# Routing stage of a macaron block: logits and Sinkhorn rounds in one block, expert sums on TensorE, two half-batches in turn

**Profiler page.** One profiled execution on the slowest core, in us unless ns is written; L12 is line 12 of the kernel. 1 busy time (PEld: TensorE's weight loads), 2 busy tenths in 40 slices (PEclk: granted clock), 3 DMA queues, 4 the chain that ended last, 5 costly groups with the idle time before them and its releaser, 6 DMA issues. The chain is left out here.

```text
span 3867.2 us, 27624 instructions
## 1 busy us (share of the span) xinstructions
PE 2728.7 (71%) x8204; PEld 1465.5 (38%) x8204; DVE 3147.4 (81%) x2562; ACT 2131.2 (55%) x2282; POOL 1277.2 (33%) x896
## 2 busy tenths in 40 slices
PE   8300288799889889989989978987896691016553
PEld 4200143346345445444534634543442450014442
DVE  5799239999999999999999999999999467972222
ACT  5300257876887787688687687678666171001111
POOL 0000336344344534634624534440110100006665
PEclk9655689999999999999999999999998895558766
DMA  6200437778778868877877777876775561015667
GB/s 257 109 3 0 136 75 163 178 167 166 171 160 173 193 140 177 182 155 161 182 163 170 159 175 170 171 171 122 146 135 115 117 258 46 0 47 172 219 215 239
DMA packets 146914, 576.14 MB, mean 149 GB/s; under 512 B 22192, under 2 KB 73968, under 8 KB 99952
## 3 DMA queue, kind: packets, MB, share of 16 engines
q0 software_dynamic: 77568, 402.71, 50.2%
q1 hardware_dynamic: 69232, 172.11, 12.2%
HBM read 154.72 MB, written 117.51 MB: 70 GB/s over the span
## 5 line engine op out<-in xcount | busy, mean ns | idle before, releaser
L1035 DVE TENSOR_TENSOR_SCAN state<-state,drive 128x2048 f32<-128x2048 f32 x512 | 2220.9, 4406 | 76.2 <-ACT state L1200 76.2
L1200 ACT ACTIVATE state<-delta,neg_a 128x2048 f32<-128x2048 f32 x512 | 1019.9, 2002 | 276.9 <-DMA state<-state 188.9
L1371 PE MATMUL ps_states<-state,ident 128*128 128x512 f32 x1800 | 903.2, 649 | 169.4 <-DMA state<-state 169.1
L931 POOL DMA_DIRECT2D state<-state x256 | 232.7, 911 | 1292.1 <-DVE state L1035 1281.4
L1371 PEld LDWEIGHTS ps_states<-state,ident 128*128 128x128 f32 x1800 | 364.5, 209 | 613.3 <-issue 401.9
L1307 PE MATMUL ps_proj<-x1t,w_in 128*128 128x512 f32 x1024 | 500.2, 625 | 72.4 <-ACT conv_in L1116 54.9
L1323 PE MATMUL ps_proj<-conv_in,tap 128*128 128x512 f32 x1024 | 456.9, 594 | 0.8 <-ACT conv_in L1116 0.5
L879 POOL DMA_INDIRECT picked<-normed_rows,slot_now x128 | 368.6, 2880 | 254.0 <-DVE gate_now L973 187.7
L895 POOL DMA_INDIRECT x<-routed_rows,row_now x128 | 330.2, 2580 | 155.1 <-issue 64.6
L1307 PEld LDWEIGHTS ps_proj<-x1t,w_in 128*128 128x128 f32 x1024 | 195.7, 197 | 339.4 <-issue 235.7
L1323 PEld LDWEIGHTS ps_proj<-conv_in,tap 128*128 128x128 f32 x1024 | 191.7, 189 | 245.7 <-issue 245.0
(11 more groups left out here) (255 smaller groups left out, 3252.0 us busy)
## 6 DMA issues: line engine op xcount, KB each, us to landing
state<-state POOLq DMA_DIRECT2D x256, 1024.0 KB, 7.7
delta<-xc POOLq DMA_DIRECT2D x24, 1024.0 KB, 11.9
normed_rows<-rows_in SPq DMA_DIRECT2D x8, 2048.0 KB, 7.4
expert<-in_experts SPq DMA_DIRECT2D x64, 256.0 KB
routed_rows<-routed SPq DMA_DIRECT2D x128, 128.0 KB
x<-in_x POOLq DMA_DIRECT2D x16, 1024.0 KB, 10.9
x_rows<-x SPq DMA_DIRECT2D x16, 1024.0 KB, 7.8
x_rows<-rows_out POOLq DMA_DIRECT2D x64, 256.0 KB, 8.7
```

Source lines behind the costliest of these rows:

```text
L931: nc.gpsimd.dma_start(out=state[held(q)][:], in_=state[held(q - 1)][:], accum_op=ALU.add).then_inc(pair_landed(b, q // 2)[0], 16)
L1035: nc.vector.tensor_tensor_scan(state[held(q)][:], state[held(q)][:], drive[j % 2][:], 0.0, ALU.mult, ALU.add).then_inc(state_ready, 1)
L1200: nc.scalar.activation(state[held(q)][:], delta[j % 2][:], ACT.Exp, scale=g.neg_a[:, j, n:n + 1]).then_inc(decay_ready, 1)
L1371: mm = nc.tensor.matmul(ps_sum[c][:], g.ident[:], state[held(q)][:, c * CH:(c + 1) * CH], start=(opening and n == 1), stop=(n == N - 1))
```

**Old kernel.**

| what | before |
|---|---|
| time of the kernel, median of 3 | 3874.86 us |
| time of the profiled execution | 3868.75 us |
| span of the profile | 3867.2 us |
| VectorE busy, over the span | 3147.4 us (81%) |
| TensorE busy, over the span | 2728.7 us (71%) |
| ScalarE busy, over the span | 2131.2 us (55%) |
| GpSimd busy, over the span | 1277.2 us (33%) |
| mean granted TensorE clock | 0.854 of full speed |

**Computes.**

```python
gate_logits = einsum('bnd,de->bne', layernorm(x), gate_w)   # 8 batches, 2048 tokens, 8 experts
t = log(clip(gate_logits, 1e-6))
for _ in range(8):                                          # Sinkhorn
    t = t - logsumexp(t, axis=tokens)
    t = t - logsumexp(t, axis=experts)
gates = exp(t)
vals, idx = top_k(swapaxes(gates, -1, -2), 2048 // 8)       # 256 tokens for each expert and batch
...                                                         # gather rows, expert matmul, scale, scatter
x = x + 0.5 * ffn(ln(x)); x = x + mixer(ln(x)); x = x + 0.5 * ffn(ln(x))
```

**Modification.** Both calls of `route` change in the same way. The Sinkhorn rounds move into the block of the logits. The weighted sum over the tokens of each expert becomes 16 accumulated matmuls, whose stationary operand is the token scale (4 columns, one for each batch of the half) and whose moving operand is the gates (32 columns); the 4 by 32 result is inverted, masked to the batch's own entries, and spread over the 128 partitions by one more matmul. The eight batches are taken as two halves of four, in turn. The half-rows are now split by tile of tokens (tiles 0 to 7 and 8 to 15) instead of by partition, so that one turn of a 128 by 128 tile gives both halves; three small VectorE operations in `top_stage` rebuild the token's number.

```diff
@@ route
-        probs = sb("probs", [P, T, NB, E])
+        rows = ctx.enter_context(nc.sbuf_tensor(f"gate_rows_{tag}", [P, NT // 2], F32))
         with ExitStack() as c1:
-            logits_stage(nc, g, x_in, xn_out, probs, tag, c1)
-        with ExitStack() as c1:
-            rows = sinkhorn_stage(nc, g, probs, tag, ctx, c1)
+            gates_stage(nc, g, x_in, xn_out, rows, tag, c1)
@@ gates_stage, was logits_stage
+    H = 2
+    HB = NB // H
...
+    def copy_rows(engine_copy, eng, i):
+        eng.wait_ge(rows_turned, 2 * (i + 1))
+        engine_copy(rows[:].rearrange("r (p t) -> r t p", t=T // 2)[:, 2 * i:2 * i + 2, :],
+                    ps_rows[i][:, 0:2 * P].rearrange("r (t p) -> r t p", p=P))
...
@@ VectorE
+        def scale_of_experts(h, i):
+            dve.wait_ge(sums_done[h], i + 1)
+            nc.vector.reciprocal(inverse[h][:], ps_sum[h]).then_inc(inverse_done[h], 1)
+            dve.wait_ge(inverse_done[h], i + 1)
+            nc.vector.tensor_tensor(expert_scale[h][:].rearrange("q b e -> q (b e)"), inverse[h][:],
+                                    own[:].rearrange("q b e -> q (b e)"), ALU.mult).then_inc(expert_done[h], 1)
+
+        def sums_of_tokens(h, i):
+            part = slice(h * HB, (h + 1) * HB)
+            dve.wait_ge(scale_spread[h], i + 1)
+            nc.vector.tensor_tensor(scaled_p[:, :, part, :].rearrange("p t b e -> p t (b e)"),
+                                    probs[:, :, part, :].rearrange("p t b e -> p t (b e)"),
+                                    ps_scale[h].unsqueeze(1).to_broadcast([P, T, HB * E]), ALU.mult
+                                    ).then_inc(token_scaled[h], 1)
+            dve.wait_ge(token_scaled[h], i + 1)
+            nc.vector.tensor_reduce(token_sum[:, :, part], scaled_p[:, :, part, :], AX.X, ALU.add).then_inc(sums_ready, 1)
+
+        def scale_of_tokens(h, i):
+            part = slice(h * HB, (h + 1) * HB)
+            dve.wait_ge(sums_ready, H * i + h + 1)
+            nc.vector.reciprocal(r[:, :, part], token_sum[:, :, part]).then_inc(r_done[h], 1)
+
+        scale_of_experts(0, 0)
+        for i in range(ITERS):
+            for h in range(H):
+                sums_of_tokens(h, i)
+                if h + 1 < H:
+                    scale_of_experts(h + 1, i)
+                elif i + 1 < ITERS:
+                    scale_of_experts(0, i + 1)
+                scale_of_tokens(h, i)
+        for k in range(2):
+            half = slice(k * T // 2, (k + 1) * T // 2)
+            nc.vector.tensor_tensor(gates[:, :, k, :, :], scaled_p[:, half, :, :],
+                                    r[:, half, :].unsqueeze(3).to_broadcast([P, T // 2, NB, E]), ALU.mult
+                                    ).then_inc(gates_done, 1)
+        for i in range(0, T // 4, 2):
+            copy_rows(nc.vector.tensor_copy, dve, i)
@@ ScalarE, after its last row
+        for i in range(1, T // 4, 2):
+            copy_rows(nc.scalar.copy, act, i)
@@ TensorE
+        def sums_of_experts(h, i):
+            pe.wait_ge(r_done[h], i + 1)
+            for t in range(T):
+                mm = nc.tensor.matmul(ps_sum[h], r[:, t, h * HB:(h + 1) * HB],
+                                      probs[:, t, h * HB:(h + 1) * HB, :].rearrange("p b e -> p (b e)"),
+                                      start=(t == 0), stop=(t == T - 1))
+            mm.then_inc(sums_done[h], 1)
+
+        def spread_scale(h, i):
+            pe.wait_ge(expert_done[h], i + 1)
+            nc.tensor.matmul(ps_scale[h], g.ones[0:HB, :], expert_scale[h][:].rearrange("q b e -> q (b e)"),
+                             start=True, stop=True).then_inc(scale_spread[h], 1)
+
+        sums_of_experts(0, 0)
+        for i in range(ITERS):
+            for h in range(H):
+                spread_scale(h, i)
+                if h + 1 < H:
+                    sums_of_experts(h + 1, i)
+                elif i + 1 < ITERS:
+                    sums_of_experts(0, i + 1)
+        pe.wait_ge(gates_done, 2)
+        for t in range(T // 2):
+            nc.tensor.transpose(ps_rows[t // 2][:, t % 2 * P:(t % 2 + 1) * P],
+                                gates[:, t, :, :, :].rearrange("p k b e -> p (k b e)"), g.ident[:]).then_inc(rows_turned, 1)
@@ sinkhorn_stage goes; its end was
-        for i in range(4):
-            dve.wait_ge(turned, 4 * (i + 1))
-            for h, half in ((1, second), (0, rows)):
-                nc.vector.tensor_copy(half[0:R, :].rearrange("r (p t) -> r t p", t=T)[:, 4 * i:4 * i + 4, :],
-                                      ps_rows[i][0:R, :].rearrange("r (t p) -> r t p", p=P)[:, :, h * HP:(h + 1) * HP]
-                                      ).then_inc(copied, 1)
...
-        sp.dma_start(rows[R:P, :], second[:]).then_inc(half_moved, 16)
@@ top_stage
+        nc.vector.tensor_scalar(idx_hi[:], idx[:], 3, 4, ALU.logical_shift_right, ALU.logical_shift_left).then_inc(indexed, 1)
+        nc.vector.tensor_scalar(idx_lo[:], idx[:], T // 2 - 1, None, ALU.bitwise_and).then_inc(indexed, 1)
+        dve.wait_ge(indexed, M // 8 + 2)
+        nc.vector.tensor_tensor(idx[:], idx_hi[:], idx_lo[:], ALU.bitwise_or).then_inc(indexed, 1)
+        dve.wait_ge(indexed, M // 8 + 3)
         nc.vector.tensor_copy(idx_f[:], idx[:]).then_inc(idx_conv, 1)
...
-        merge(nc.vector.tensor_scalar(merged_i[1][:], ps_mirror[0:R, M:2 * M], float(NT // 2), None, ALU.add))
+        merge(nc.vector.tensor_scalar(merged_i[1][:], ps_mirror[0:R, M:2 * M], float(T // 2), None, ALU.add))
```

More of the change, by code:

```diff
@@ L158, in route, with gates_stage @@
         nc.all_engine_barrier()
-def logits_stage(nc, g, x_in, xn_out, probs, tag, ctx):
+def gates_stage(nc, g, x_in, xn_out, rows, tag, ctx):
     def sb(name, shape, dt=F32):
@@ L193, in logits_stage @@
     row_out = [sem(f"row_out{u}") for u in range(U)]
+    H = 2
+    HB = NB // H
+    probs = sb("probs", [P, T, NB, E])
+    r = sb("token_scale", [P, T, NB])
+    token_sum = sb("token_sum", [P, T, NB])
+    scaled_p = sb("scaled_probs", [P, T, NB, E])
+    gates = sb("gates", [P, T // 2, 2, NB, E])
+    own = sb("own_batch", [HB, HB, E])
+    expert_scale = [sb(f"expert_scale{h}", [HB, HB, E]) for h in range(H)]
+    inverse = [sb(f"inverse{h}", [HB, HB * E]) for h in range(H)]
+    inverse_done = [sem(f"inverse_done{h}") for h in range(H)]
+    ps_sum = [ps_logit[h][0:HB, 0:HB * E] for h in range(H)]
+    ps_scale = [ps_logit[H + h][:, 0:HB * E] for h in range(H)]
+    ps_rows = ps_turn
+    own_made, probs_ready, sums_ready, gates_done, rows_turned = (
+        sem(n) for n in ("own_made", "probs_ready", "sums_ready", "gates_done", "rows_turned"))
+    r_done, sums_done, expert_done, scale_spread, token_scaled = (
+        [sem(f"{n}{h}") for h in range(H)] for n in ("token_scale_done", "expert_sums_done", "expert_scale_done",
+                                                     "scale_spread", "token_scaled"))
     eps_set, summed, wide_set, stats_done, moments_done, std_done, rstd_done, shift_done = (
@@ L204, in landed, with _ @@
         return (first_in[t // TP], 16) if b == 0 else (row_in[b % U], (b // U + (b % U > 0)) * 16)
+    @block.gpsimd
+    def _(pool):
+        nc.gpsimd.memset(own[:], 0.0).then_inc(own_made, 1)
+        pool.wait_ge(own_made, 1)
+        nc.gpsimd.affine_select(out=own[:], in_=own[:], compare_op=ALU.not_equal, fill=1.0,
+                                base=0, pattern=[[1, HB], [0, E]], channel_multiplier=-1).then_inc(own_made, 1)
     @block.sync
@@ L236, in _ @@
         nc.vector.memset(eps[:], LN_EPS).then_inc(eps_set, 1)
+        for h in range(H):
+            nc.vector.memset(r[:, :, h * HB:(h + 1) * HB], 1.0).then_inc(r_done[h], 1)
         nc.vector.memset(wide[:], 0.0).then_inc(wide_set, 1)
@@ L273, in _ @@
         flat = probs[:].rearrange("p t b e -> p (t b e)")
-        nc.vector.tensor_scalar(flat, flat, CLIP, None, ALU.max)
+        nc.vector.tensor_scalar(flat, flat, CLIP, None, ALU.max).then_inc(probs_ready, 1)
+        def scale_of_experts(h, i):
[4 more added lines that the diff above has]
+                                    own[:].rearrange("q b e -> q (b e)"), ALU.mult).then_inc(expert_done[h], 1)
@@ new lines, in scale_of_tokens @@
+        def scale_of_tokens(h, i):
+            part = slice(h * HB, (h + 1) * HB)
+            dve.wait_ge(sums_ready, H * i + h + 1)
+            nc.vector.reciprocal(r[:, :, part], token_sum[:, :, part]).then_inc(r_done[h], 1)
+        dve.wait_ge(probs_ready, 1)
+        dve.wait_ge(own_made, 2)
+        scale_of_experts(0, 0)
[7 more added lines that the diff above has]
+                scale_of_tokens(h, i)
@@ new lines, in _ @@
+        for h in range(H):
+            dve.wait_ge(r_done[h], ITERS + 1)
+        for k in range(2):
[5 more added lines that the diff above has]
+            copy_rows(nc.vector.tensor_copy, dve, i)
@@ L350, in _ @@
                                 logit_rows[:, t * P:(t + 1) * P], g.ident[0:R, 0:R]).then_inc(logits_turned, 1)
[L353 to L383, removed]
```

(18 more changed lines are left out.)

**Effect.** The edit saved 1.6% of the run time.

| what | before | after |
|---|---|---|
| time, median (runs) | 3876.55 us (4) | 3814.77 us (4) |
| lowest and highest | 3873.5, 3882.03 | 3813.29, 3821.82 |
| profiled execution, its span | 3868.75, 3867.2 us | 3821.82, 3820.3 us |
| VectorE busy over the span | 3147.4 us | 3107.9 us |
| TensorE busy over the span | 2728.7 us | 2787.8 us |

The ratio is 0.9842, with a 95% interval of 0.9825 to 0.9858: 61.8 us less by the medians, and between 55 and 68 us by the interval. Of the seven later executions of the kernel before that the experiments are compared with, one took 12789.84 us and counts in no ratio.

The account below looks back on a forecast made before the run. Each route was taken as a serial chain on VectorE. Net 14.5 us outside the rounds and 6.5 us inside were summed to 21 to 23 us a route, 45 us for both, hence 3829 us, range 3803 to 3858.

Parts of the forecast that it names:

- The wait between logits and rounds: Between logits and rounds, VectorE's 11.16 us idle in each route goes, since rounds no longer wait for the last row stores.
- The end of the rounds and the index operations: After the rounds, fewer turns and copies and a plain barrier save some 4.5 us a route; index operations add about 1.2.
- The rounds: Sinkhorn rounds, weighted multiplication and reduction moved to TensorE: 7.2 us a round against 8.0, 6.5 us saved in eight rounds.
- The time of the sums: TensorE's sums in each half of a round: 16 float32 matmuls, 32 passes, estimated at 1.8 to 3.3 us.
- The pass: One pass of TensorE's sums in the rounds: estimated 45 ns at full clock and 90 ns at half.
- The clock: TensorE's clock in the rounds: expected between half and full, as TensorE is busy over half the time; half-period 3.6 us.
- a full clock: Case of the rounds with TensorE's clock staying full: half-period 3.1 us, kernel about 3815 us.
- 14.5 and 6.5 us a route: Net 14.5 us saved outside the rounds and 6.5 us inside the eight rounds, for each route.
- the alternation: In the rounds, TensorE's sums take turns with VectorE's work; about 1.3 us follows before the other half's sums can start.
- The way to the other side: Rival in the rounds: clock stays 1.2 GHz, pass 130 ns, round 11.6 us, kernel 3904 us; slower given 0.04.

**Why the prediction was right, and where a term was mis-sized.**

The measured outcome was 3876.55 us before and 3814.77 us after, 61.8 us less. The forecast was 3829 us, 45 us less, with a range of 3803 to 3858 us; the time fell inside it.

**The main cause.** Each of the two routes is a serial chain on VectorE, and three pieces of it went. First, VectorE no longer waits for the last row stores before the first round. It had stood idle for 11.16 us there, and putting that wait alone back made it idle for 11.44 us in a route and the kernel 25.7 us slower (3840.5 us). Second, the eight rounds take 51.5 us instead of 64.2 us. With the old arithmetic alone put back, a round took 8.0 us for 6.16 us, and the kernel 27.0 us more (3841.7 us). Third, the stretch between the rounds and the search takes 4.4 us instead of 9.4 us, less 1.0 us for three index operations; this was read from the traces, and no run isolates it. Twice 11.2, 12.7 and 4.0 us are 55.8 us of the 61.8 us. The interval of the ratio, 55 to 68 us, holds that sum at its lower end; the last 6 us are of the size by which unchanged stages differ between executions, and their cause stays open.

**The wait between logits and rounds.** The forecast gave the full 11.16 us for each route, because the trace had VectorE idle there with nothing of its own left to do. That was right, and the store wait put back alone shows that the rows' normalisation and stores set it: the end of the block itself accounts for about 0.4 us.

**The end of the rounds and the index operations.** The forecast had 4.5 us saved and 1.2 us added; 5.0 and 1.0 us came. Eight turns took 1.97 us where sixteen had taken 3.62 us, and the DMA of the second half-rows is gone.

**The rounds.** The forecast named the right limit: the sums on TensorE, followed by the expert scale and the spreading matmul, since VectorE's own work of a half (2.6 us by the forecast, 2.4 us measured) is shorter than that chain. The time of the sums was mis-sized; the rest of the chain was 1.2 us for a forecast 1.3 us. The forecast took 45 ns a pass at full clock and 90 ns at half, a clock in between, 3.6 us a half and 7.2 us a round, so 6.5 us saved in eight rounds. A round took 6.16 us, and 12.7 us were saved. Two terms were wrong, and they pulled against each other:

- The pass. Thirty-two passes of 32 columns took 1.87 us at half clock with the latency of the last, and so went by at about 56 ns each (in a run with one more matmul of 256 columns behind them, whose result nobody reads, that one started 1.80 us after the first pass), not at 90 ns. At full clock, in the same run, they took 1.03 us to that start, 32 ns each, not 45 ns. The forecast set its two figures beside turns of 75 ns and a pair of passes of 0.69 us, but they do not follow from these. With one group of eight batches the passes had 64 columns and the sums took 3.58 us: the time goes with the columns. The Trainium skill, page TensorE: Matmul & The Clock Gate, section Step-by-step: what each phase is for, says that a load's time scales with its columns and that loads are pulled ahead of matmuls in flight. The trace agrees with the second, with 1.69 us of loads inside 1.87 us of matmuls; no run here isolates the first.
- The clock. TensorE was busy for 79% of the rounds and the forecast expected the clock somewhere in between; it stayed at 0.50, 1.2 GHz, through the rounds of both routes. In the profiled execution of the kernel with the added matmul of 256 columns the clock was 1.00 for most of the first route's rounds; there the sums took 1.10 us and a half 2.37 us.

So the saving in the rounds was twice the forecast's because a pass was cheap even at half clock; the hope for a faster clock was not met.

**Luck in the numbers.** For a full clock the forecast had a half of 3.1 us and a time of about 3815 us, and 3.08 us and 3814.77 us were measured. That agreement is luck: the clock was the lower one, and a pass at the lower clock happened to cost about what the forecast's sum needed at the higher one (1.87 us for the sums, 1.8 us in the forecast). The traces also give the change only 55.8 us of the 61.8 us. The forecast's own terms, 14.5 and 6.5 us a route, make 42 us for both routes; the 45 us of its sum are 3 us more than they give.

**What made TensorE's sums pay.** Moving the sums is not enough. With one group of eight batches in place of two halves, the sums took 3.58 us at half clock with VectorE idle beside them, and a round 8.5 us on average, more than the 8.0 us of the old arithmetic; the kernel took 3854.3 us, 39.6 us more than the kernel after and 12.6 us more than with the old rounds in the new block. The forecast counted on the alternation and said so only in passing. It is what turns the move of the sums from a loss into a gain: 1.4 us of one half's multiplication and reduction lie under every 1.87 us of the other half's sums.

**The way to the other side.** The forecast's strongest rival was 130 ns a pass at a clock that stays low. The clock did stay low, but a pass cost less than half of that.

**What to carry to other kernels.**

An idle stretch between two blocks is worth its whole length when the engine that bounds the kernel waits there for stores that nobody in the next block reads; look at what ends the block, and put the next work into the same block. A reduction moved from the bounding engine to an idle one pays by what lies over it: split the work into two independent halves first, and price the new chain (sums, small operations, spread) against the old engine's work on the other half. Price many small matmuls by their columns at the clock that the rows around them show, without a charge for each small weight load, and do not count on the clock rising because TensorE looks busy.

**What the runs showed of the hardware.**

- The granted clock did not follow TensorE's busy share. It stayed at 0.50 through 46.24 us in which TensorE was busy for 79% with the sums and the spreading. The end of the first route's logits, before it, had held 1.00 with TensorE busy for 5.26 of 6.00 us. The clock fell at about 128.1 us, near the end of the turns of the logits, which TensorE had begun after 1.81 us idle. With one group of eight batches the clock averaged 0.50 to 0.70 in windows of 4.5 to 20 us, with TensorE busy for about half of most of them. The Trainium skill, page TensorE: Matmul & The Clock Gate, section What's actually happening, writes that "the default state is throttled, and activity releases the throttle"; in these 46.24 us TensorE was active for 79% and the throttle was not released, and no run here shows why.
- With a filling matmul of 256 columns in every half, TensorE was busy without a gap or almost so, and the clock still stayed at 0.50 for 12.33 us in the first route and for some 38 us in the second, before it rose. Executions of that one kernel spread from 3804.2 to 3828.5 us.
- The times of small VectorE operations fell less than their width: the reciprocal of 4x32, 32 elements in a partition, took 0.35 us, and that of 128x64, with 64, took 0.53 us; the product of 4x32 took 0.18 us, and the product of 128x512 took 0.69 us.
